# A graph network on one core: the convolution's weights as 512 columns, and one multiply for two edge columns

**Trace summary.** How to read it: one execution, slowest core, us unless ns; L and a number is a source line. 1 busy time by engine, 2 the same in 40 slices (tenths; PEclk the granted TensorE clock), 3 DMA queues, 4 the chain that set the end, 5 groups by cost and what they waited for, 6 DMA issues and landing times.

```text
span 2379.1 us, 11901 instructions
## 1 busy us (share of the span) xinstructions
PE 805.0 (34%) x2563; PEld 411.9 (17%) x2563; DVE 1391.6 (58%) x1899; ACT 323.6 (14%) x428; POOL 1372.5 (58%) x1261
## 2 busy tenths in 40 slices
PE   9669999001000530000017777750000880000000
PEld 2134554001000210000003333320000660000000
DVE  9967886194120249943979999999507425281000
ACT  0056665000000001200020000002100230000000
POOL 7877777788677710773047775001870068437776
PEclk9879999555555665555555555555555895555555
DMA  3295443410000010101021111001001010100000
GB/s 99 65 358 183 123 124 114 163 35 35 1 14 2 13 58 27 35 11 61 0 80 45 47 44 38 18 8 55 10 13 56 35 30 7 62 17 25 25 25 19
DMA packets 74625, 129.55 MB, mean 54 GB/s; under 512 B 32541, under 2 KB 57758, under 8 KB 72166
## 3 DMA queue, kind: packets, MB, share of 16 engines
q1 hardware_dynamic: 24214, 69.63, 7.8%
q0 software_dynamic: 40064, 18.67, 4.7%
q10 hardware_dynamic: 10320, 40.98, 4.7%
HBM read 61.47 MB, written 57.58 MB: 50 GB/s over the span
## 4 chain that ended last, share of the span: by engine, by line
POOL 47%; DVE 24%; issue 20%; DMA 5%; PE 2%; DVEq 1%; ACT 1%; SPq 0%; POOLq 0%; ACTq 0%
POOL xd L636 11%; POOL ring_rows L614 8%; POOL bufG L648 8%; POOL out L626 6%; POOL landing L653 6%; POOL cand_feeders L648 3%; DVE bufB L1964 3%; DVE bufB L1353 2%; DVE bufN L1976 2%; DVE bufA L1333 2%; DMA ring_rows<-xd 1%; POOL messages L653 1%; PE ps L928 1%; PE ps L916 1%; POOL short_slots L653 1%
## 5 line engine op out<-in xcount | busy, mean ns | idle before, releaser
L648 POOL DMA_INDIRECT bufG<-edge_table,x_src_i x138 | 184.4, 1336 | 453.0 <-DMA edge_table<-xd 286.9
L894 PE MATMUL ps<-w2c_sb,bufN 65*128 65x384 f32 x392 | 266.2, 864 | 151.5 <-DVEq L1975 80.5
L614 POOL DMA_INDIRECT ring_rows<-edge_table,ring_idx x196 | 191.6, 978 | 175.6 <-DMA ring_idx<-src_slot_i 116.0
L636 POOL DMA_INDIRECT xd<-in_x,dst_i x196 | 249.9, 1275 | 67.6 <-issue 64.5
L626 POOL DMA_INDIRECT out<-ring_rows,ring_idx x196 | 196.4, 1002 | 115.5 <-DMA ring_rows<-xd 57.8
L614 POOL DMA_INDIRECT ring_rows<-node_records,ring_idx x196 | 191.0, 974 | 62.5 <-issue 61.9
L894 PEld LDWEIGHTS ps<-w2c_sb,bufN 65*128 65x128 f32 x392 | 124.7, 331 | 292.1 <-issue 180.6
L653 POOL DMA_INDIRECT landing<-bufG,x_own_i x138 | 150.3, 1089 | 42.1 <-issue 42.1
L811 PE MATMUL ps<-bufB,link_f 128*128 128x32 f32 x10 | 3.2, 412 | 440.4 <-DVE bufB L1353 440.4
L1442 DVE TENSOR_TENSOR xs<-xs,bufG 128x1344 f32<-128x1344 f32 (+1 forms) x15 | 22.0, 1465 | 222.5 <-DMA bufG<-landing 222.1
L1056 ACT ACTIVATE bufA<-xd 128x1344 f32<-128x1344 f32 (+1 forms) x20 | 24.8, 1246 | 772.7 <-DVE xd L1379 541.8
(11 more groups left out here) (437 smaller groups left out, 2179.6 us busy)
## 6 DMA issues: line engine op xcount, KB each, us to landing
bufB<-in_x ACTq DMA_DIRECT2D x27, 512.0 KB, 3.9
out<-bufB ACTq DMA_DIRECT2D x25, 512.0 KB, 2.7
edge_table<-xd SPq DMA_DIRECT2D x12, 672.0 KB, 3.0
bufG<-landing SPq DMA_DIRECT2D x12, 672.0 KB, 5.8
node_records<-bufA SPq DMA_DIRECT2D x4, 1700.0 KB, 6.6
node_records<-bufG SPq DMA_DIRECT2D x4, 1700.0 KB, 8.7
bufN<-in_wt_cols ACTq DMA_DIRECT2D x30, 224.0 KB, 3.5
bufG<-in_x SPq DMA_DIRECT2D x4, 1600.0 KB, 11.1
```

What stands on the lines that cost most here:

```text
L614: pool.indirect_dma_start(ring_rows[:, h, c * width:(c + 1) * width], None, table, bass.IndirectOffsetOnAxis(ap=ring_idx[:, h, c:c + 1], a ...
L636: pool.indirect_dma_start(xd[:, c, :], None, x[0:NR, :], bass.IndirectOffsetOnAxis(ap=dst_i[:, c:c + 1], axis=0)).then_inc(xd_landed, 16)
L648: pool.indirect_dma_start(dest(c), None, table, bass.IndirectOffsetOnAxis(ap=idx[:, c:c + 1], axis=0)).then_inc(landed, 16)
L894: mm(ps[:, k % 6, 0:R_DIM], hid[s][:, c * P:(c + 1) * P], w2c_sb[:], start=True, stop=True).then_inc(r_ready, 1)
```

**Timings so far.**

| what | value |
|---|---|
| median of 3 runs | 2379.22 us (2378.14 to 2379.44) |
| the profiled execution's own time | 2380.89 us |
| its span | 2379.1 us |
| PE (TensorE matmul) busy | 805.0 us, 34% |
| DVE (VectorE) busy | 1391.6 us, 58% |
| POOL (GpSimd) busy | 1372.5 us, 58% |
| ACT (ScalarE) busy | 323.6 us, 14% |
| mean granted TensorE clock | 0.608 |

**Computes.**

```python
R = relu(abs_distances[:, None] @ w1 + b1) @ w2 + b2          # E x R_DIM
Fj = features[src]                                            # 8 scalars, 8 vectors of 3
for i, (mo, lo) in enumerate(RS):                             # RS = [(8, 0), (8, 1)]
    acc = zeros((E, mo, 2 * lo + 1))
    for j, (mi, li) in enumerate(RS):
        Rb = R[:, ...].reshape(E, mo, mi, n_lf)
        Fb = Fj[:, ...].reshape(E, mi, 2 * li + 1)
        for k, lf in enumerate(range(abs(lo - li), lo + li + 1)):
            acc = acc + NORM[i] * einsum('euv,ef,evi,ofi->euo', Rb[..., k], Y[lf], Fb, C)
    ...
out = zeros(...).at[dst].add(msg)
```

**Modification.** The prepared weights become four blocks of 128 columns instead of three: the block that two outputs share is stored twice, in the second and third place, and TensorE writes all 512 columns for every edge column. The features of an edge become 64 values, four groups of 16 that stand opposite the four blocks; two copies per group of columns, over 8 and 16 values per edge, make them. One multiply over 2 x 512 elements then takes the place of three. The order of the sums changes with the blocks. One setup copy is added, and a small setup tile now uses the room of another.

```diff
-        w2c_sb = sb("w2c_sb", [HID + 1, R_DIM])
+        R_ALL = 4 * 2 * MULT * MULT
+        w2c_sb = sb("w2c_sb", [HID + 1, R_ALL])
...
-        FW = 5 * MULT
+        FW = 8 * MULT
...
-                    mm(ps[:, k % 6, 0:R_DIM], hid[s][:, c * P:(c + 1) * P], w2c_sb[:],
+                    mm(ps[:, k % 6, 0:R_ALL], hid[s][:, c * P:(c + 1) * P], w2c_sb[:],
                        start=True, stop=True).then_inc(r_ready, 1)
...
+            block = 2 * MULT * MULT
+            link(V.tensor_copy(w2c_sb[:, 2 * block:3 * block], w2c_sb[:, block:2 * block]))
...
-            PER = 13 + 4 * PAIRS
+            PER = 15 + 2 * PAIRS
...
-                    note(V.tensor_scalar(feats[:, :, 4 * MULT:FW], feats[:, :, 2 * MULT:3 * MULT], -1.0, None, ALU.mult))
+                    note(V.tensor_scalar(feats[:, :, 5 * MULT:6 * MULT], feats[:, :, 2 * MULT:3 * MULT], -1.0, None, ALU.mult))
+                    note(V.tensor_copy(feats[:, :, 4 * MULT:5 * MULT], feats[:, :, 3 * MULT:4 * MULT]))
+                    note(V.tensor_copy(feats[:, :, 6 * MULT:FW], feats[:, :, 0:2 * MULT]))
                     settle()
...
                         b = (2 * q) % 6
-                        rr, f = ps[:, b:b + 2, :], feats[:, 2 * q:2 * q + 2, :]
-                        note(V.tensor_tensor(
-                            prods[q % 3][:, :, 0:4 * MM].rearrange("p c (k f) -> p c k f", k=2 * MULT),
-                            rr[:, :, 0:4 * MM].rearrange("p c (k f) -> p c k f", k=2 * MULT),
-                            f[:, :, 0:2 * MULT].unsqueeze(2).to_broadcast([P, 2, 2 * MULT, 2 * MULT]), ALU.mult))
-                        for o in range(2):
-                            multiplied[q] = note(V.tensor_tensor(
-                                prods[q % 3][:, :, (4 + 2 * o) * MM:(6 + 2 * o) * MM].rearrange("p c (u f) -> p c u f", u=MULT),
-                                rr[:, :, 4 * MM:R_DIM].rearrange("p c (u f) -> p c u f", u=MULT),
-                                f[:, :, (2 + o) * MULT:(4 + o) * MULT].unsqueeze(2).to_broadcast([P, 2, MULT, 2 * MULT]),
-                                ALU.mult))
+                        f = feats[:, 2 * q:2 * q + 2, :].rearrange("p c (b f) -> p (c b) f", f=2 * MULT)
+                        multiplied[q] = note(V.tensor_tensor(
+                            prods[q % 3].rearrange("p c (b u f) -> p (c b) u f", b=4, u=MULT),
+                            ps[:, b:b + 2, :].rearrange("p c (b u f) -> p (c b) u f", b=4, u=MULT),
+                            f.unsqueeze(2).to_broadcast([P, 2 * 4, MULT, 2 * MULT]), ALU.mult))
...
-                                             sums[:, :, 1 + m, :].unsqueeze(3).to_broadcast([P, U, MULT, 3]),
+                                             sums[:, :, (3, 1, 2)[m], :].unsqueeze(3).to_broadcast([P, U, MULT, 3]),
```

More of the change, by code:

```diff
@@ L286, in gnn_kernel @@
         gw2c_sb = sb("gw2c_sb", [P, 2, P])
-        gb2c_row = sb("gb2c_row", [P, NQ, D])
+        gb2c_row = diag[:].rearrange("p (q d) -> p q d", d=D)
         gb2c_col = sb("gb2c_col", [P, 1])
@@ L1247, in _ @@
             link(V.tensor_copy(gb2_row[:], gb2c_row[:, 0, :]))
-            link(V.tensor_tensor(gb2c_row[:], gb2c_row[:], id_sb[:].rearrange("p (q d) -> p q d", d=D), ALU.mult))
-            link(V.tensor_reduce(gb2c_col[:], gb2c_row[:].rearrange("p q d -> p (q d)"), AX.X, ALU.add))
+            link(V.tensor_tensor(gb2c_row, gb2c_row, id_sb[:].rearrange("p (q d) -> p q d", d=D), ALU.mult))
+            link(V.tensor_reduce(gb2c_col[:], gb2c_row.rearrange("p q d -> p (q d)"), AX.X, ALU.add))
             w2_l = [w2_sb[:, k * MULT * MULT:(k + 1) * MULT * MULT].rearrange("p (u v) -> p u v", u=MULT) for k in range(3)]
             w2_k = w2_sb[:, 3 * MULT * MULT:R_DIM].rearrange("p (u v k) -> p u v k", u=MULT, k=3)
[L1256 to L1260, removed]
+            w2_b = w2c_sb[:].rearrange("p (b u t v) -> p b u t v", b=4, u=MULT, t=2)
+            w2_m, w2_x = (w2_b[:, 0], w2_b[:, 3]), w2_b[:, 1]
+            link(V.tensor_scalar(w2_m[0][:, :, 0, :], w2_l[0], norm[0] * w000 * y0, None, ALU.mult))
+            link(V.tensor_scalar(w2_m[0][:, :, 1, :], w2_l[1], norm[0] * w011 * c1, None, ALU.mult))
+            link(V.tensor_scalar(w2_m[1][:, :, 0, :], w2_l[2], norm[1] * w110 * c1, None, ALU.mult))
             link(V.tensor_scalar(w2_x[:, :, 1, :], w2_k[:, :, :, 1], f_turn, None, ALU.mult))
-            for dest, f in ((w2_m[:, 1, :, 1, :], f_along), (w2_x[:, :, 0, :], f_across)):
+            for dest, f in ((w2_m[1][:, :, 1, :], f_along), (w2_x[:, :, 0, :], f_across)):
                 link(V.tensor_scalar(dest, w2_k[:, :, :, 2], f, None, ALU.mult))
```

**After the run.** Run time went up by 1.8%.

| | before | after |
|---|---|---|
| median of 4 runs | 2379.33 us | 2422.52 us |
| ratio to before | | 1.0181 (95% interval 1.0169 to 1.0194) |
| span of the profiled execution | 2379.1 us | 2420.0 us |
| PE busy | 805.0 us | 887.2 us |
| DVE busy | 1391.6 us | 1388.9 us |

The changed kernel is slower by 43.2 us. All of it lies in the convolution: there the first matmul record starts at 1230.95 us (1233.25 before) and the segment scan behind the stage starts at 1632.17 us (1591.37 before), so the stage takes 401.2 us instead of 358.1.

What follows compares the result with a forecast made beforehand. It took VectorE to bound the convolution before, and a loop through VectorE and TensorE after: 27.9 us per group against 25.0, 2.7 to 2.9 more in each of 14 groups, about 38 us, giving 2417 us, range 2400 to 2427.

Steps and rivals of the forecast that it cites:

- The loop through both engines: Convolution group: TensorE fills three pairs during VectorE's serial part, then both alternate; 27.9 us per group against 25.0.
- The limit before: Convolution stage before the change: bound by VectorE, busy 94.8 of 100 us, with TensorE at 75.4.
- a VectorE that stays the limit: Convolution: if VectorE stayed the limit, the change would gain some 6 us in all.
- The rate of the stream: TensorE's matmul records in the convolution: 0.87 us apart with 512 columns instead of 0.65, 24.3 us per group.
- The stops of TensorE: Convolution: TensorE starts a group only after the group before's last multiply, and then has banks for three pairs.
- The two copies: VectorE's serial part in each convolution group: two added copies cost about 0.45 us, making 10.44 us into 10.9.
- The other terms: Rest of a group: first multiply 1.2, restart 0.1, sixteen records 13.9, drain and wait 0.6, last multiply 1.2 us.
- The saving on VectorE: Convolution multiplies: one of 1024 elements takes about 1.2 us; lost starts save some 0.12 us per pair, 0.9 per group.
- The prediction's other side: Convolution: denser stream lifts the clock to 2.4 GHz, VectorE remains the limit, time 2373 us; chance of faster 0.12.

**Why the prediction was right.**

The forecast was 2417 us (2400 to 2427), slower; 2422.52 us was measured, against 2379.33 before. The loop through both engines that made the forecast is the one that the trace shows; single terms of it were off.

**The main cause.** TensorE writes a third more columns at 1.2 GHz, and this turns it from the engine that waits into the one that is waited for. The matmul widened alone, with VectorE's three multiplies left as they were, took 2419.53 us against 2378.80: 40.7 of the 43.2 us. VectorE's part alone (the single multiply and the copies, with 384 columns written) took 2374.75 us. The single multiply isn't slow; it waits. Most of the loss is paid where TensorE waits for free banks: with eight banks in the round instead of six it fell from 43.2 us to 9.

**The limit before.** The prediction had VectorE as the limit, at 94.8 busy us of 100. That was so, but narrowly: TensorE's last record of a group ended 0.48 us before VectorE took the last pair of columns. When VectorE's part alone was shortened, that room was gone, its last multiply of a group came 0.04 us after TensorE's last record, and the gain was 4 us (2 to 7 by the interval) where the prediction had reckoned with 6 for a VectorE that stays the limit. A busy share of 75% had hidden that TensorE, once the first banks of a group are freed, needs about as long for the rest of it as VectorE.

**The rate of the stream.** Predicted was a spacing of 0.87 us for records of 512 columns, by proportion from 0.65 us. Measured: a stretch of 14 records takes 12.31 us and one of 12 takes 10.61, so the spacing is 0.85 to 0.87 us. The Trainium skill, "TensorE: Matmul & The Clock Gate", section "Wait — 56ns, not 53.3ns?", gives 426.7 ns from start to start for back-to-back matmuls of 512 columns at 1.2 GHz. If a record of this 32-bit matmul is counted as two such, the estimate by that figure is 0.853 us, and the trace agrees; no run here shows what a record stands for.

**The stops of TensorE.** The step that mattered was not the busy sum. TensorE needs 24.3 us of columns per group by that spacing, less than the 25.14 us that a group lasted before. By this alone there would be no loss. The prediction went through the group instead. A group is seven pairs of edge columns, and the six PSUM banks hold three pairs. TensorE fills them while VectorE is in its serial part, the work between a group's last multiply and the next one's first; then it stops until the first multiply frees two banks, runs four pairs, and may start the next group only when the last multiply has ended. The trace shows this loop: 10.68 us serial part, 1.34 us to TensorE's restart, 14.67 us to the end of its last record, 1.27 us to the last multiply's end, 27.96 in all; the prediction had 27.9. This is a group ahead of which VectorE idles 0.39 us; ahead of every other group it is 0.87, so the mean is longer. With a fourth pair of banks and the same 512 columns, the kernel took 2387.95 us, 9 us over before instead of 43. So about four fifths of the loss is TensorE's waiting for free banks, and the rest goes with the stream itself, whose records with two short stops last 25.69 us per group in that kernel.

**Terms that were mis-sized.** The two copies were put at 0.45 us of the serial part. On the mean of the 13 serial parts between groups, it grew from 10.60 us to 10.96, by 0.36. The copies' own durations, 225 and 318 ns, add up to more, but part of each one overlaps the next: the first starts at 1439.91 and lasts 0.25, the second starts at 1440.08. The other terms, from the first multiply's start to the last one's end, were put at 17.0 us and took 1.34 + 14.67 + 1.27 = 17.28. That the sum of 27.9 lies so close to 27.96 is partly luck, as in that group the serial part fell 0.22 short and the rest ran 0.28 over.

**The size.** 28.23 us per group against 25.14, over 14 groups, is 43.3 us. The prediction's own sum, 27.9 against 25.0, makes 2.9 us per group and 40.6 in all; it wrote 2.7 to 2.9 and took the lower end, 38 us, without naming a term for the difference. Measured was 3.09.

**The saving on VectorE.** One multiply over 1024 elements took 1221 ns (1.2 us predicted). The Trainium skill, "VectorE: DVE Perf Modes", section "The TRN2 errata — SBUF-src ops pay a fixed extra latency per instruction", has (N + 151) / 0.96 ns for a 32-bit add of two tensors with N elements per partition. The estimate by it for 1024 elements is 1224 ns; the trace agrees, although this is a multiply and one operand lies in PSUM. The saving was real, but VectorE's multiplies were no longer what the group waited for.

**The clock.** The prediction's other side was a denser stream that lifts the clock to 2.4 GHz; it argued that 8.05 us without a pause ran at 1.2 GHz before. This held: stretches of 12.31 us stayed there too, and with the fourth pair of banks TensorE was busy 95.7 us of 100, still at 0.50. But the clock rose in another way. With zero weights added up to 128 rows instead of 65, nothing else changed, the granted clock was 0.81 in the stage and the time 2375.47 us, close to what the prediction had for a risen clock (2373). So the slow clock is a condition of the loss, beside the room in PSUM.

**What to carry to other kernels.**

Work moved from the limiting engine to one with a lower busy share isn't free when both pass buffers to each other: follow one turn of the loop through both engines, with the number of buffers, and compare its length, not the busy shares. When a producer is slowed, first ask how many buffers it can fill while the consumer is in its serial part; here one more pair of banks took back four fifths of the loss. And before a matmul is widened, look at the clock that its stage is granted.

**What the runs showed of the hardware.**

- The granted clock differed with the rows of the matmul: over 65 rows, stretches of 12.31 us without a pause stayed at 1.2 GHz (0.50 in the stage); over 128 rows the same 512 columns showed 0.81, with stretches at 2.4 GHz (12 records in 5.42 us at 1.00). Why is open; the runs show only that the rows were what was changed.
- The weight load of the same matmul, off the path here, took 337 ns at the median in the changed kernel and 190 ns with 128 rows, where the clock was 0.81 on the mean.
